# Sixteen chunks in line, and residual and x ahead of the inverse on the DMA queue

### What does this kernel compute?

```python
qkvz = layernorm(x) @ W_in            # q, k, v, z
q, k, v = silu(causal_conv4(q, k, v)) # 4 taps, per channel
q, k = l2norm(q) * HD**-0.5, l2norm(k)
g, beta = -A * softplus(a + dt_bias), sigmoid(b)
for t in range(T):                    # S: 64 x 64 for each batch and head
    S = S * exp(g[t])
    S = S + outer(k[t], (v[t] - k[t] @ S) * beta[t])
    o[t] = q[t] @ S
x = x + (norm_w * rmsnorm(o) * silu(z)) @ W_o
x = x + ffn(layernorm(x))             # 256 -> 512 -> 512 -> 128, relu * 2
```

### What was edited?

The loop goes: all sixteen chunks are written out on every engine, with constants where the loop had registers. On SyncE, the wait and the load of the second residual and the wait and the load of x now stand ahead of the inverse's way out and back. The blocks keep their place as the last item, so the residual and x stand ahead of both.

```diff
         def each_chunk(eng, chunk):
 
-            chunk(fixed(0))
-            chunk(fixed(1))
-            with eng.Fori(0, 5) as i:
-                chunk(At(2 * i + 2, 0, i + 1, 2, i))
-                chunk(At(2 * i + 3, 1, i + 1, 3, i))
-            for c in range(12, NC):
+            for c in range(NC):
                 chunk(fixed(c))
...
                 if prev:
                     store(m1, 1)
-                if nxt:
-                    put_inverse(n1)
-                    get_inverse(n1)
                 sp.wait_ge(*is_empty("Wo0", at))
                 load_residual(at, 1)
                 if nxt3:
                     sp.wait_ge(*is_full("V1", n1))
                     load_x(n3)
+                if nxt:
+                    put_inverse(n1)
+                    get_inverse(n1)
                 if nxt2:
                     put_blocks(n2)
                     get_blocks(n2)
```

### What does the profiler show before the change?

One profiled execution on the slowest core, in us unless ns is written; L12 is line 12 of the kernel. 1 busy time (PEld: TensorE's weight loads), 2 busy tenths in 40 slices (PEclk: granted clock), 3 DMA queues, 4 the chain that ended last, 5 costly groups with the idle time before them and its releaser, 6 DMA issues.

```text
span 1598.8 us, 51434 instructions
## 1 busy us (share of the span) xinstructions
PE 1283.1 (80%) x21312; PEld 946.1 (59%) x21312; DVE 968.1 (61%) x1797; ACT 677.7 (42%) x1000; POOL 1060.7 (66%) x1244
## 2 busy tenths in 40 slices
PE   1436548888998979888889979897888889899886
PEld 1413337575766666565757666675757576667575
DVE  6444465767585846675575847666675758573331
ACT  1322324454454526363544536362535445453331
POOL 4001757777868676886777686867777787868910
PEclk9656656999999979999999989999999999998997
DMA  7931121222314041414123140404131231403100
GB/s 184 64 67 39 32 60 39 47 75 43 80 27 96 11 88 29 91 32 91 31 46 77 30 94 4 105 18 91 33 75 46 42 80 28 95 12 81 31 8 5
DMA packets 195891, 89.04 MB, mean 56 GB/s; under 512 B 168256, under 2 KB 182848, under 8 KB 195392
## 3 DMA queue, kind: packets, MB, share of 16 engines
q1 hardware_dynamic: 195648, 85.60, 25.7%
HBM read 64.06 MB, written 21.50 MB: 54 GB/s over the span
## 4 chain that ended last, share of the span: by engine, by line
PE 52%; issue 12%; DVE 11%; DMA 7%; POOL 7%; ACT 6%; SPq 4%; POOLq 0%; DVEq 0%; ACTq 0%
PE conv_bank L575 8%; PE pair L583 8%; PE pair L653 5%; PE pair L591 5%; DVE cv L1172 4%; POOL diagw L448 3%; PE pair L676 3%; PE pair L739 3%; POOL inverse L485 3%; DMA inverse_scratch<-inverse 3%; DMA xc<-x_scratch 2%; SPq L350 2%; PE pair L669 2%; PE pair L720 2%; PE pair L687 2%
## 5 line engine op out<-in xcount | busy, mean ns | idle before, releaser
L1172 DVE SCALAR_TENSOR_TENSOR cv<-conv_bank,conv_sb,cv 128x256 f32<-128x256 f32 x768 | 315.9, 475 | 229.7 <-ACT cv L914 229.5
L485 POOL TENSOR_TENSOR inverse<-inverse,outer 128x31 f32<-128x31 f32 (+15 forms) x496 | 318.1, 641 | 38.9
L483 POOL TENSOR_TENSOR outer<-blocks,inverse 128x31 f32<-128x31 f32 (+15 forms) x496 | 285.5, 576 | 74.9 <-DMA blocks<-blocks_scratch 40.5
L575 PE MATMUL conv_bank<-xc,w_qk_sb 128*128 128x268 f32 x512 | 178.9, 480 | 143.2 <-DVE cv L1172 75.4
L583 PE MATMUL pair<-w_v_sb,xc 128*64 128x512 f32 x1024 | 228.1, 598 | 0.0
L575 PEld LDWEIGHTS conv_bank<-xc,w_qk_sb 128*128 128x128 f32 x512 | 104.4, 225 | 190.6 <-DVE cv L1172 97.4
L448 POOL TENSOR_TENSOR diagw<-scan_start,w_tok 128x1024 f32<-128x1024 f32 x32 | 60.8, 1901 | 223.4 <-DVE w_tok L1204 152.3
L914 ACT ACTIVATE cv<-conv_bank,conv_sb 128x256 f32<-128x256 f32 x256 | 111.9, 475 | 175.7 <-PE conv_bank L575 134.4
L459 POOL TENSOR_TENSOR qk<-qk,cum 128x1024 f32<-128x1024 f32 x64 | 154.0, 2427 | 17.4 <-issue 13.8
L583 PEld LDWEIGHTS pair<-w_v_sb,xc 128*64 128x64 f32 x1024 | 71.1, 138 | 136.9 <-issue 135.0
L496 POOL TENSOR_TENSOR zo<-zo,zg 128x1024 f32<-128x1024 f32 x32 | 80.9, 2529 | 97.0 <-ACT zo L976 77.3
(11 more groups left out here) (149 smaller groups left out, 2362.3 us busy)
## 6 DMA issues: line engine op xcount, KB each, us to landing
decay<-decay_scratch SPq DMA_DIRECT2D x64, 256.0 KB, 5.2
cum<-cum_scratch SPq DMA_DIRECT2D x64, 256.0 KB, 4.3
blocks<-blocks_scratch SPq DMA_DIRECT2D x16, 512.0 KB, 3.6
inverse_scratch<-inverse SPq DMA_DIRECT2D x16, 512.0 KB, 2.7
V<-inverse_scratch SPq DMA_DIRECT2D x64, 128.0 KB, 3.4
blocks_scratch<-Lt_lo SPq DMA_DIRECT2D x32, 128.0 KB, 3.2
blocks_scratch<-Lt_hi SPq DMA_DIRECT2D x32, 128.0 KB, 3.3
xc<-x_scratch SPq DMA_DIRECT2D x16, 134.0 KB, 2.9
```

What stands on the lines that cost most here:

```text
L483: link(tt(part, blocks[:, 0:r, r:r + 1].broadcast_to([LANES, r, w]), inverse[:, r:r + 1, r:BLK].broadcast_to([LANES, r, w]), ALU.mult), 2 * n)
L485: link(tt(inverse[:, 0:r, r:BLK], inverse[:, 0:r, r:BLK], part, ALU.subtract), 2 * n + 1)
L575: mm(bank_a[n % 2][:, 0:B * CW], w_qk_sb[:, 128 * n:128 * n + 128], xc[:, at.par, :, :].rearrange("p b t -> p (b t)"), start=True, stop=Tr ...
L1172: ins = stt(c4, bank_a[k][:, 0:B * CW].rearrange("p (b t) -> p b t", t=CW)[:, :, tap:tap + C], conv_sb[:, n, tap:tap + 1], c4, ALU.mult, A ...
```

### What were the times without the change?

| | before |
|---|---|
| median of 3 runs | 1601.7 us |
| lowest, highest | 1599.62, 1603.65 us |
| profiled execution | 1600.56 us, span 1598.8 us |
| TensorE matmul busy | 1283.1 us (80%) |
| GpSimd busy | 1060.7 us (66%) |
| VectorE busy | 968.1 us (61%) |
| ScalarE busy | 677.7 us (42%) |
| chain that ended last | PE 52%, issue 12%, DVE 11%, DMA 7%, POOL 7%, ACT 6%, SPq 4% |
| mean granted TensorE clock | 0.895 |
| instructions; instruction queues | 51434; 2.90 MB and 0.54 MB |
| x load, issue to landing | 2.9 us |

### Faster or slower?

The kernel now needs 3.8% less time.

The changed kernel takes 1540.22 us (median of 4 runs, 1535.92 to 1544.53), against 1600.66 us of the kernel before, timed beside it: a ratio of 0.9624 (95% interval 0.9585 to 0.9663), 60 us less. The forecast was 97 us less.

What follows compares the result with a forecast made beforehand. TensorE was taken to bound the stretch where the order changes; 54 us of x waits, 20 us of slower matmuls and 23 us of back edges made 97 us off 1601.7, or 1505 us, 8 in 10 between 1478 and 1545.

Steps and rivals of the forecast that it cites:

- The wait for x is on the path and goes away: TensorE's 4.79 us stall for x, in thirteen chunks: 62 us, less some 8 us for shorter waits in straight chunks.
- The inverse is not held back by x: On SyncE's queue, x issued ahead of the inverse does not delay it, since the inverse's own wait ends later.
- The slower matmuls behind the wait give 20 us: Four TensorE matmuls after the x wait take 2.15 us instead of 1.07; about 1.5 us per chunk gained.
- Nothing is added: Removing the loop adds no instruction-fetch cost: bodies are too long for code to stay; 3.4 MB already moves for 51434 instructions.
- The loop's four back edges give 23 us: Inverse to next inverse takes 90.6 us across a back edge, 84.8 us inside a turn; four edges at 5.8 us.
- The order as a whole: x ahead of the inverse on SyncE's queue: 54 us of TensorE's waiting plus 20 us of slower matmuls.
- GpSimd has just enough slack: GpSimd waits about 9 us a chunk; chunks shortened by 6 to 7 us still fit, with little left.
- The rival that straight code is slower to fetch: Fetching sixteen bodies stalls engines 8 us in ten chunks; with waits given back to GpSimd, 1615 us; slower: 0.03.

### Why was the prediction right in direction and too large by 37 us?

The main cause of the measured outcome: the changed queue takes away all of TensorE's waiting for x, 57.1 us in thirteen chunks, and the straight code takes away the stalls behind four back edges of the loop. Against that, TensorE now runs through its small corner products while 1 MB of decay loads fills the DMA engines; it stalls there up to 2.8 us for its next packet of instructions, and its clock falls after the stall. With these loads moved to where TensorE works on long matmuls, and nothing else changed, the kernel took 1488.9 us in place of 1540.2.

- **The wait for x is on the path and goes away: right.** The forecast had 54 us for it; the trace of before has 57.1 us over thirteen chunks, that of after none. The inverse is not held back by x, as forecast: x is issued 3.7 us ahead of it. Not all of it is won: TensorE's waits for VectorE's part of the convolution grew from 19.1 to 28.5 us.
- **The slower matmuls behind the wait give 20 us: this step failed.** The forecast took the lower clock for a cost of that one wait. TensorE's busy time in thirteen chunks was 988.6 us before and 989.7 us after. The slow matmuls behind x went, and as many came back in the corner products and the solve, where 32 small matmuls took 1.06 us in place of 0.69. With the decay loads moved away the busy time was 948.0 us, so the gain from the clock was there, 41 us of it, and was not collected. A pause of 2.1 us put there by hand, in that kernel, cost 53 us in all; TensorE's matmuls in the thirteen chunks took 37 us more.
- **"Nothing is added": this step failed too.** The forecast looked at the amount of instructions, which indeed did not grow (3.44 MB before, 3.12 MB after), and not at when they have to come. TensorE arrives at the second corner product 5.9 us after the issue of the decay loads, and not 11.3 us after it, and its stalls for issue there went from 2.0 to 16.2 us. With the new order in the old loop they were the same 16.2 us, with the straight code in the old order 0.7 us: they belong to the order. With the loads 2 us later, the kernel took 1503.8 us.
- **The loop's four back edges give 23 us: right in kind, and not excluded in size.** Straight code alone, in the old order, took 1563.8 us, a ratio of 0.979 or about 34 us less, with 22 to 46 us by the interval. Some 6 us of these are shorter waits for x (50.8 us against 57.1), since in straight code x mostly follows the inverse after some 7 us and in the loop after 8 us.
- **The order as a whole** was to give 74 us, wait and clock together. Alone, in the old loop, it gave 37 us (1560.0 us, 0.9769). Here lies the error of the sum; the loop's term, by the medians 11 us too small, made up for some of it. The parts alone add up to some 71 us, the whole gave 60; the intervals, 12 us wide to either side of each part, are wide enough for that difference.
- **GpSimd has just enough slack: it had enough.** Its busy time per chunk is 66.0 us; in the kernel with the loads moved, a chunk of 78.7 us went through with 66.3 us of it, and no wait of TensorE's is put down to it. It was named as what may give time back; what did was the instruction supply.
- **The rival that straight code is slower to fetch** fell: straight code alone is faster. Its mechanism, TensorE stalled for instructions, was real, but the long stalls came with a busy DMA, not with the loop's absence. Its price of 1615 us does not add up either: 8 us in ten chunks on top of 1505 us are 1585 us, and for the remaining 30 us it has no row.

The sum of the forecast, 1505 us, was about that of a kernel in which the time bought is not partly spent again: with the loads moved, it is 1489 us.

The Trainium skill, in "Runtime: NRT & Kernel Launch", section "Instruction fetch mechanics", has each engine's instructions come in 16 KiB blocks of 256, over a DMA queue of its own, and calls the cost of crossing a block's edge "mostly hidden". For TensorE the trace agrees on the block, with packets of 16 KB on a queue of its own and stalls at one place in every 256 instructions; the instructions of all the other engines came in packets of 8 KB over one further queue. On the cost the measurement differs, with up to 2.8 us at an edge where data loads fill the engines, and 42 us over thirteen chunks. The same section says that a taken branch out of the current window forces a fetch before execution can go on. The traces agree: the wait for issue in front of the gated transpose, 8.5 us in four times with four back edges, is missing in straight code.

What stays open: why the clock stayed up in two of the twelve chunks with the pause, and in two chunks of the changed kernel with edge stalls of 1.25 and 0.87 us. Also how the loads delay the packet: the two kernels with moved loads show that the stalls shrink when the loads are out of the way, not the path by which they do it.

### What carries over to other kernels?

When a wait is taken away, look at what the engine will do in the microseconds after it, and what else runs then: here it moved a stretch of tiny matmuls under a burst of loads. Place bulk loads under long instructions (32 matmuls in 7 us), not under short ones (64 matmuls in 1.2 us), as the short ones need several times the instructions per microsecond. Count a lower clock behind a wait as gained only if no other pause of 2 us stands in the same stage.

### What did the runs show of the hardware that was not expected?

- TensorE stalls at the edge of a packet of 256 instructions when data fills the DMA engines: up to 2.79 us, 27 us in the corner stretch of thirteen chunks, against 5.5 us with the loads elsewhere. It went on 1.2 to 1.7 us after the packet had landed.
- A pause of 2.1 us among small matmuls took TensorE from 2.4 to 1.2 GHz in ten of twelve chunks. Stalls of 1.3 to 1.5 us in the later outputs stage of the changed kernel were followed by no fall.
- Semaphore increments issued in a row by TensorE's queue cost about 0.15 us each: 40 made an idle time of 6.38 us and 12 one of 2.13 us.
